# Where the shifted bias line is split, spread and laid out: in the first expert stage or in the second attention

### Which function is being tuned?

```python
def _L1_attn_ref(x, Wqkv, Wout, Wpos, coeffs):
    ...
    pos_feat = table[idx]                      # idx from |i - j| alone
    pos_bias = jnp.einsum('ijf,hf->hij', pos_feat, Wpos)
    qkv = jnp.einsum('bsd,ed->bse', x, Wqkv)
    q, k, v = jnp.split(qkv, 3, axis=-1)       # 16 heads of 8
    logits = jnp.einsum('bihd,bjhd->bhij', q, k) * scale + pos_bias[None]
    attn = jax.nn.softmax(logits, axis=-1)
    out = jnp.einsum('bhij,bjhd->bihd', attn, v).reshape(B, S, D)
    return jnp.einsum('bsd,ed->bse', out, Wout)
```

### Which lines change?

The split and the spread are taken out of experts b. In attention two, SyncE loads `line_d` and `pick`, GpSimd splits the line between the second gather and the second power, and SyncE writes the parts and brings them back in four transfers, behind the stacks of batch 0 and ahead of its first `tops`. The tile holds 224 instead of 256 columns for each head and lag class, so each row of 224 bf16 (448 bytes) is a piece of its own in DRAM. 3584 such pieces make one transfer (32 partitions x 112), 14336 all four. `load(at(1))`, which waits for the normed rows of batch 0 (`x2_ready`), now stands ahead of the transfers of `minus`, and TensorE waits for `minus_in` ahead of its first transpose instead of ahead of the scores. It waits for the whole line ahead of the first body.

```diff
--- before.py
+++ after.py
@@ -29,9 +29,6 @@
 HD = W // H
 DELTA = 2 * T - 1
 UPAD = 2 * P
-ARRAY = 32
-LINE_PARTS = 3
-LINE = H * DELTA * UPAD
 GROUP = T * P
 REGION = NB * N + GROUP
 BLOCKS = NB * N // GROUP + E
@@ -869,8 +866,6 @@
         chosen = sb("chosen", [P, NB * T])
         at_least = sb("at_least", [P, NB * T, E])
         its = sb("its", [P, NB * T, E])
-        whole = sb("whole", [P, LINE // P])
-        lparts = sb("lparts", [P, LINE_PARTS, LINE // P], BF16)
         x = [sb(f"x{i}", [P, T, W]) for i in range(4)]
         w = [sb(f"w{i}", [P, ALL]) for i in range(4)]
         xT = [sb(f"xT{i}", [P, GROUP]) for i in range(2)]
@@ -901,33 +896,6 @@
             for e in experts:
                 r = which(eng, fill, e, SPARE - GROUP)
                 eng.dma_start(rows_of(src, r), zeros[:]).then_inc(sem("fill_out"), 16)
-
-        def split_line(pool):
-
-            own = Own(pool, sem("pool_own"), sem("pool_passed"))
-            pool.dma_start(whole[:], io["line_d"].rearrange("h n -> (h n)").rearrange("(p n) -> p n", p=P)).then_inc(sem("whole_in"), 16)
-            pool.wait_ge(sem("whole_in"), 16)
-            for a in range(LINE_PARTS - 1):
-                own.did(nc.gpsimd.tensor_copy(lparts[:, a], whole[:]))
-                own.wait()
-                rest = whole[:] if a == 0 else lparts[:, 2]
-                own.did(nc.gpsimd.tensor_tensor(rest, whole[:], lparts[:, a], ALU.subtract))
-                own.wait()
-            pool.dma_start(io["lparts_d"].rearrange("a p n -> p a n"), lparts[:]).then_inc(sem("line_out"), 16)
-
-        def spread_line(pool):
-
-            pool.wait_ge(sem("line_out"), 16)
-            LAST = LINE - ARRAY
-            flat = keep.line[:].rearrange("r h d n -> r (h d n)")
-            PIECES = 4
-            for k in range(PIECES):
-                first, past = LINE // PIECES * k, min(LINE // PIECES * (k + 1), LAST)
-                for a in range(LINE_PARTS + 1):
-                    pool.wait_ge(sem("y_ps"), PIECES * k + a + 1)
-                    src = bass.AP(io["lparts_d"].tensor, a % LINE_PARTS * LINE + first, [[1, ARRAY], [1, past - first]])
-                    pool.dma_start(flat[ARRAY * a:ARRAY * (a + 1), first:past], src).then_inc(sem("line_in"), 16)
-            pool.wait_ge(sem("line_in"), 16 * PIECES * (LINE_PARTS + 1))
 
         with nc.Block() as block:
 
@@ -964,9 +932,6 @@
             def _(pool):
                 nc.gpsimd.memset(zeros[:], 0.0).then_inc(sem("zeros_ready"), 1)
                 nc.gpsimd.memset(ones8[:], 1.0).then_inc(sem("ones8_ready"), 1)
-                if not gated:
-                    split_line(pool)
-                    spread_line(pool)
 
             @block.vector
             def _(dve):
@@ -1125,6 +1090,7 @@
     ROWS_MAX = P - 2
     STACK = 16 * 2 * PARTS
     VC = HD + 1
+    ARRAY = 32
     TILES = G * T
     ALL = GROUPS * TILES
     SETS = ALL // G
@@ -1132,6 +1098,8 @@
     PER = TILES // 2
     LEAD = 2 * PER
     BANKS = 3
+    WIN = UPAD - ARRAY
+    LINE = H * DELTA * UPAD
 
     def sem(name):
         return g.sem(f"c_{name}")
@@ -1172,7 +1140,9 @@
         mT = sb("mT", [TILES, 2, P], BF16)
         pick = sb("pick", [P, ARRAY], BF16)
         pick_f = sb("pickf", [P, ARRAY])
-        line = keep.line
+        line = sb("line", [P, H, DELTA, WIN], BF16)
+        whole = sb("whole", [P, LINE // P])
+        lparts = sb("lparts", [P, PARTS, LINE // P], BF16)
         pT = [sb(f"pT{i}", [P, G, N]) for i in range(2)]
         oT = sb("oT", [P, N])
         rden = sb("rden", [P, T, G])
@@ -1315,16 +1285,24 @@
                 load(at(0))
                 for d, name in ((wq, "wq"), (wk, "wkk"), (wv, "wvv"), (wout, "wout"), (gw, "gw")):
                     sp.dma_start(d[:], io[name]).then_inc(sem("w_in"), 16)
-                sp.dma_start(pick_f[:], io["pick"]).then_inc(sem("pick_in"), 16)
+                sp.dma_start(whole[:], io["line_d"].rearrange("h n -> (h n)").rearrange("(p n) -> p n", p=P)).then_inc(sem("whole_in"), 16)
+                sp.dma_start(pick_f[:], io["pick"]).then_inc(sem("whole_in"), 16)
+                load(at(1))
                 sp.wait_ge(sem("minus_ready"), 1)
                 sp.dma_start(io["minus_d"].rearrange("r n -> (r n)").rearrange("(p n) -> p n", p=P), minus[:]).then_inc(sem("minus_out"), 16)
                 sp.wait_ge(sem("minus_out"), 16)
                 sp.wait_ge(sem("pad_ready"), 2)
                 sp.dma_start(kst[ROWS_MAX:P].rearrange("r h n -> r (h n)"), io["minus_d"]).then_inc(sem("minus_in"), 16)
-                load(at(1))
                 put_parts(at(0))
                 for j in range(GROUPS):
                     stack(at(0), j)
+                sp.wait_ge(sem("line_split"), 1)
+                sp.dma_start(io["lparts_d"].rearrange("a p n -> p a n"), lparts[:]).then_inc(sem("line_out"), 16)
+                sp.wait_ge(sem("line_out"), 16)
+                apart(sp, sem("sp_passed"))
+                for a in range(PARTS + 1):
+                    src = bass.AP(io["lparts_d"].tensor, a % PARTS * LINE, [[1, ARRAY], [UPAD, H * DELTA], [1, WIN]])
+                    sp.dma_start(line[a * ARRAY:(a + 1) * ARRAY].rearrange("r h d n -> r (h d) n"), src).then_inc(sem("line_in"), 16)
                 tops(at(0), 0)
                 bodies(sp, body)
                 store(at(NB - 1))
@@ -1357,9 +1335,20 @@
                             out=io["zs_d"], out_offset=bass.IndirectOffsetOnAxis(ap=slot[:, t:t + 1], axis=0),
                             in_=xs[:, t, :], in_offset=None).then_inc(sem("scat"), 16)
 
-                def selector():
-                    pool.wait_ge(sem("pick_in"), 16)
+                def split_line():
+
+                    pool.wait_ge(sem("whole_in"), 32)
                     nc.gpsimd.tensor_copy(pick[:], pick_f[:]).then_inc(sem("pick_ready"), 1)
+                    for a in range(PARTS - 1):
+                        ops.did(nc.gpsimd.tensor_copy(lparts[:, a], whole[:]))
+                        ops.wait()
+                        dst = whole[:] if a == 0 else lparts[:, 2]
+                        ins = nc.gpsimd.tensor_tensor(dst, whole[:], lparts[:, a], ALU.subtract)
+                        if a == 0:
+                            ops.did(ins)
+                            ops.wait()
+                        else:
+                            ins.then_inc(sem("line_split"), 1)
 
                 def body(s, on):
 
@@ -1378,7 +1367,7 @@
                     nc.gpsimd.memset(vst[k][:], 1.0).then_inc(sem("vst_ones"), 1)
                 power(1)
                 gather(at(1))
-                selector()
+                split_line()
                 power(2)
                 split(at(1), pool, nc.gpsimd, ops)
                 bodies(pool, body, ops, C_POOL)
@@ -1570,6 +1559,8 @@
                         others(s, p, on)
 
                 pe.wait_ge(sem("w_in"), 80)
+                pe.wait_ge(sem("pad_ready"), 2)
+                pe.wait_ge(sem("minus_in"), 16)
                 front_turn(at(0))
                 front_qk(at(0), 0)
                 front_qk(at(0), 1)
@@ -1579,13 +1570,12 @@
                 front_turn(at(1))
                 front_qk(at(1), 0)
                 front_qk(at(1), 1)
-                pe.wait_ge(sem("pad_ready"), 2)
-                pe.wait_ge(sem("minus_in"), 16)
                 for n in range(2 * LEAD):
                     scores(at(0), n)
                     if n == TILES + 2:
                         pe.wait_ge(sem("qk_taken"), 4)
                         tops_turn(at(0), 0)
+                pe.wait_ge(sem("line_in"), 64)
                 pe.wait_ge(sem("pick_ready"), 1)
                 bodies(pe, body)
                 s = at(NB - 1)
@@ -2087,7 +2077,6 @@
         keep.rows = sb("rows", [P, NB * T], U32)
         keep.bias = sb("bias", [P, H, DELTA, P])
         stage(attention_one)
-        keep.line = sb("spread_line", [P, H, DELTA, UPAD], BF16)
         if stages >= 2:
             stage(experts, "b", "xs_d", "ys_d", "wb", False)
         if stages >= 3:
```

### What does the profiler show before the change?

The page is one execution under the profiler, slowest core; times in us unless marked ns, Lnnn a source line. Parts: engine busy times, 40 slices in busy tenths (PEclk is TensorE's granted clock), DMA queues, the critical chain, the costliest instruction groups (busy, mean ns, idle before and its releaser), DMA issues. The chain is left out here.

```text
span 2441.7 us, 49267 instructions
## 1 busy us (share of the span) xinstructions
PE 2019.2 (83%) x15436; PEld 1039.5 (43%) x15436; DVE 1503.8 (62%) x4598; ACT 1079.1 (44%) x2723; POOL 811.0 (33%) x829
## 2 busy tenths in 40 slices
PE   7488887786485998898899889889888989769886
PEld 5255565555353233333333333333333333336553
DVE  6377888887213766766676676567567767333266
ACT  3355556553132354454454445445444545422221
POOL 5557888886101111112112201212120120000166
PEclk9788999998697799999999999999999999879999
DMA  2331101100593211111111111111111111044332
GB/s 74 108 141 33 35 30 34 34 30 31 173 256 117 70 58 43 58 57 57 39 55 60 41 54 57 58 40 62 53 52 40 59 51 36 15 157 165 114 95 86
DMA packets 96985, 172.81 MB, mean 71 GB/s; under 512 B 17366, under 2 KB 45030, under 8 KB 96246
## 3 DMA queue, kind: packets, MB, share of 16 engines
q1 hardware_dynamic: 86536, 143.49, 18.0%
q0 software_dynamic: 9072, 24.41, 3.5%
q10 hardware_dynamic: 1152, 2.10, 0.2%
HBM read 118.25 MB, written 59.04 MB: 73 GB/s over the span
## 5 line engine op out<-in xcount | busy, mean ns | idle before, releaser
L1609 ACT ACTIVATE c_pT<-c_u 128x512 f32<-128x512 f32 x1024 | 574.5, 596 | 664.0 <-PE c_u L1416 664.0
L1739 DVE CUSTOM_DVE_ANT_0 c_sums<-c_s,bias 128x512 f32<-128x512 f32 x1024 | 664.6, 686 | 327.5 <-PE c_s L1398 297.2
L1398 PE MATMUL c_s<-c_kst,c_qst 126*128 126x512 bf16 x1024 | 336.3, 397 | 91.2 <-DVE c_tops L1739 77.9
L1416 PE MATMUL c_u<-spread_line,c_pick 128*32 128x512 bf16 x4096 | 322.6, 392 | 0.0
L1430 PE MATMUL c_o<-c_pT,c_vst 128*32 128x256 f32 x4096 | 316.8, 387 | 0.6 <-ACT c_pT L1609 0.5
L1408 PE MATMUL c_u<-c_qst,c_kst 128*128 128x512 bf16 x1024 | 313.5, 387 | 0.2 <-ACT c_pT L1609 0.2
L1356 POOL DMA_INDIRECT zs_d<-c_xs,c_slot x64 | 63.3, 988 | 486.1 <-DVE c_slot L1801 469.6
L1398 PEld LDWEIGHTS c_s<-c_kst,c_qst 126*128 126x128 bf16 x1024 | 88.0, 101 | 250.1 <-DVE c_tops L1739 166.2
L508 ACT ACTIVATE v<-a_bank,gain 128x64 f32<-128x64 f32 x768 | 166.3, 345 | 54.0 <-DVE vp L721 53.9
L1430 PEld LDWEIGHTS c_o<-c_pT,c_vst 128*32 128x32 f32 x4096 | 125.1, 112 | 111.1 <-issue 9.3
L374 PE MATMUL a_bank<-wv,xT 128*128 128x512 f32 x256 | 153.7, 686 | 19.1 <-ACT v L508 15.2
(11 more groups left out here) (266 smaller groups left out, 2970.7 us busy)
## 6 DMA issues: line engine op xcount, KB each, us to landing
c_kst<-parts_d SPq DMA_DIRECT2D x192, 96.0 KB
c_qst<-parts_d SPq DMA_DIRECT2D x192, 96.0 KB
parts_d<-c_parts SPq DMA_DIRECT2D x32, 384.0 KB, 3.3
d_w<-in_wd SPq DMA_DIRECT2D x24, 384.0 KB, 3.2
b_w<-in_wb SPq DMA_DIRECT2D x24, 321.0 KB, 4.4
bias_d<-line_d SPq DMA_DIRECT2D x16, 448.0 KB
bias<-bias_d SPq DMA_DIRECT2D x1, 7168.0 KB, 21.8
b_x<-xs_d SPq DMA_DIRECT2D x24, 256.0 KB, 3.3
```

What stands on the lines that cost most here:

```text
L1398: nc.tensor.matmul(s_ps[bank_of(n)][:], qst[0:ROWS_MAX, h, t * P:(t + 1) * P], kst[0:ROWS_MAX, h, :], start=True, stop=True).then_inc(sem( ...
L1416: mm = nc.tensor.matmul(u_ps[bank_of(n)][ARRAY * k:ARRAY * (k + 1), :].rearrange("k (t q) -> k t q", t=T), pick[:], line[:, G * j + i, T - ...
L1609: nc.scalar.activation(pT[n // G % 2][:, n % G, :], u_ps[bank_of(n)][:], ACT.Exp).then_inc(sem("exp_done"), 1)
L1739: v.tensor_tensor_reduce(sums[n % 2][:], s_ps[bank_of(n)][:], bias, 1.0, -3.0e38, ALU.add, ALU.max, top_s[j % 2][:, k:k + 1]).then_inc(sem ...
```

### What were the times without the change?

| | before |
|---|---|
| median of 3 executions | 2441.17 us (2438.68 to 2443.51) |
| the profiled execution: its own time | 2443.51 us |
| its span in the profile | 2441.7 us |
| TensorE matmul busy | 2019.2 us, 83% |
| VectorE busy | 1503.8 us, 62% |
| ScalarE busy | 1079.1 us, 44% |
| GpSimd busy | 811.0 us, 33% |
| mean DMA traffic | 71 GB/s, 172.81 MB |
| TensorE clock granted, mean | 0.929 of full speed |

### Faster or slower?

The edit cost 0.87% of the run time.

The changed kernel takes 2461.67 us (2459.34 to 2465.8) against 2440.68 us, a ratio of 1.0087 with a 95% interval of 1.0069 to 1.0104: 21 us slower, 17 to 25 us by the interval (four executions of each).

The account below looks back on a forecast made before the run. Experts b was taken as bound by transfers, the head of attention two as a chain with nothing else for TensorE. The sum was 2441 + 32.6 (late first body) - 15 (experts b), about 2459 us, range 2446 to 2477.

Parts of the forecast that it names:

- experts b without the 16 pieces: Experts b, held to be bound by transfers while the line is spread: removing 16 pieces gives back about 15 us.
- constant rows ahead of TensorE's first transpose: Head of attention two: constant rows now go behind the load of batch 1, so the first transposes come 5.8 us later.
- the split line written to DRAM: Head of attention two, behind the stacks: the parts, after stacks issued by 809.3 us, land near 812, priced at 2.75 us.
- the four transfers of the line: Head of attention two, after the parts land: 6.42 MB in 448-byte pieces take 33 us, estimated between 24 and 48 us.
- the row maxima behind them: Head of attention two: the tops queue behind the line and need another 6.3 us before the first body.
- first body late, against before: Attention two: the first body starts near 851 us instead of 818.8 us, 32.6 us late.
- from the first matmul of the line to the end: Bodies of attention two onward: later bodies cannot win the delay back, as TensorE is busiest there; no further change counted.
- The strongest way to the other side: Line moves at about 400 GB/s in 16 us, experts b gives back 22 us: about 2435 us; chance of faster 0.09.

### Why was the prediction right, and where its terms were off?

The forecast was a slower kernel at 2459 us; it measured 2461.67 us, 21 us slower than before (ratio 1.0087, 1.0069 to 1.0104). The main cause is the one that was named: the line of the position bias now comes in at the head of attention two, where TensorE has nothing else to do. TensorE stands still for 35.0 us there until the last of four transfers has landed, and the head of the stage, from its first load to the first matmul that reads the line, grew from 58.1 to 99.4 us. The first expert stage, rid of the same traffic, gave back only 19.2 us. That the sum came so close is in part luck. Two terms were too small by 9.4 and 4.3 us and one was missing, two others were off by 4.6 and 4.2 us the other way, and the errors cancelled:

| step | forecast, us | measured, us |
|---|---|---|
| experts b without the 16 pieces | -15 | -19.2 |
| constant rows ahead of TensorE's first transpose | +5.8 | +5.8 (14.6 to 20.4 us after the first load) |
| the split line written to DRAM | 2.75 | 12.2 |
| the four transfers of the line | 33 | 37.3 |
| the row maxima behind them | 6.3 | 1.7 |
| first body late, against before | +32.6 | +41.7 |
| from the first matmul of the line to the end | 0 | +2.0 |

**Experts b.** The step was that this stage was bound by its transfers, 5.07 us a block with a piece beside it and 4.04 us without. It holds. In the changed kernel TensorE is busy 40.00 of 40 us in the middle of the stage, where it was busy 33.33, and the DMA share fell from 0.89 to about 0.65. With 16 transfers of 448 KB put back, into a tile that nothing reads and without GpSimd's split of the line, the time from the first to the last of the 24 blocks went from 90.2 to 115.6 us (109.4 in the kernel before). The saving was undersized mostly because the late blocks, taken as the pace without pieces, were not quite the free pace: with the transfers gone the 24 blocks follow each other at 3.92 us on average (90.2 us over 23 steps), not 4.04.

**The constant rows.** That the load of batch 1, which waits for normed rows, now stands ahead of two short transfers for which TensorE waits, was priced at 5.8 us. With that order alone undone, the first transposes came at 14.6 us again and the head took 92.6 instead of 99.4 us. Of the 6.8 us, 5.4 were this delay, still there when the parts were written. A delay at the start of a chain was handed on nearly in full, because all that follows it, the copies of q and k, the parts and the line, is issued in order by one engine.

**The write of the parts.** This was the step that failed most. The write of the split line to DRAM was taken for 2.75 us, from a short transfer with nothing ahead of it; it took 12.2 us. Moved ahead of the 24 transfers that stack the copies of q and k, the same write landed in 2.1 us, so it had been waiting behind them. Yet the head lost only 0.5 us by that, since the line's transfers then stood behind the stacks themselves and took 49.2 us instead of 37.3. Ahead of an idle TensorE the queue of transfers was the chain, and moving one link ahead of another in it changed nothing. The stacks keep only part of the transfer engines busy: the DMA share was 0.39 from 785 to 797 us in the changed kernel and 0.20, at 78 GB/s, from 807 to 809 us. With the write moved, the share was still 0.22 from 820 to 825 us, though the line had been issued since 806 us. Three of sixteen engines would be 0.19, and the outermost count in the source of half the stacks is 3; that three engines hold up all that is behind is argued from these figures, and no run changes the stacks. The Trainium skill, DMA: Bandwidth & Descriptors, section on queues, rings and completion order, states that each transfer engine takes the transfers of one issuing queue in ring order; the 49.2 us and the share of 0.22 agree with that.

**The four transfers.** The forecast was 33 us, between 24 and 48 us, argued from 512-byte pieces that moved at 152 GB/s with the transfer engines half busy. The size was near the measured 37.3 us, the reason was wrong, so that much is luck. The pieces taken for comparison were copies from DRAM to DRAM, which write no partitions at all. With unbroken rows of 57,280 bytes instead of 448-byte pieces the transfers took the same 37.3 us, for an eighth more bytes; with rows not shifted by two bytes, 37.3 us; issued by two engines at once, 37.1 us. With as many bytes as in the unbroken rows written into all 128 partitions by each transfer, from one list of 128 rows, they took 20.7 us, the wait of TensorE fell from 35.5 to 18.6 us and the head from 99.9 to 83.5 us. So the time was set by the span of 32 partitions that each transfer wrote: a mean of 172 GB/s in pieces and 197 in rows, against 354 (406 to 414 in windows of 5 us) over 128 partitions. The Trainium skill, SBUF — State Buffer, section on the DMA port swizzle, states that partitions 0 to 31 reach 8 of 16 ports and measures 189 GB/s for them at 1 MiB; the means of 172 and 197 GB/s agree with about half the full rate. Its section on issuing two DMAs to hit both halves measures a gain of only 6%; here the gain was 0.2 of 37.3 us, and the trace agrees that it hardly helps.

**The row maxima.** The first body also waits for the row maxima of the scores. They were thought to need two full trips behind the line, 6.3 us. Their first transfer was already in the queue behind the line, and the second could be issued 0.2 us after the line had landed, so only the second showed, 1.7 us.

**The bodies.** Behind the head one body of work follows per batch. The 2.0 us beyond the first body were not in the sum. After the wait the granted clock of TensorE is still 0.50, the 1.2 GHz level, and the matmuls reach their short duration later: a group of eight that reads the line takes 1.04 us at 851.02 and again at 853.82, and 0.62 us at 856.49, where before the change it took 1.04 us at 820.19 and 0.62 us at 822.97 already. One more group runs slow, and from the start of the first group to that of the third it is 5.5 us instead of 4.3. That is 1.2 us; the rest of the 2.0 us is not explained, and no run tried either.

The strongest way to the other side had been the line at 400 GB/s. That is a real rate of this chip (402 GB/s for a load of the bias into all partitions, 406 for the line cut that way), but not one that the transfers into 32 partitions reached.

### What carries over to other kernels?

A transfer that is moved from a busy stage to the head of the next one is paid nearly in full if the first engine there waits for it; compare what the crowded stage really loses (19 us of 135 here) with the bare length of the transfer at the new place (37 us, and 12 us more in the queue ahead of it). Price a load by the number of partitions that each transfer writes and by the outermost count of its source before looking at the size of its pieces. And price a short transfer by what is queued ahead of it, not by its own length.

### What did the runs show of the hardware that was not expected?

- Transfers into 32 partitions moved 172 GB/s on average in 448-byte pieces (DMA share 1.18) and 197 GB/s in whole rows (0.93 from 821 to 859 us); transfers into 128 partitions moved 354 GB/s on average and 406 GB/s in a window at a share of 1.00. A DMA share near 1 is therefore no sign that the full rate is reached. The Trainium skill, DMA: Bandwidth & Descriptors, gives 512 bytes as the smallest piece for the full rate; the 448-byte pieces, slower per byte than the rows, agree with that, though far more was lost by the 32 partitions.
- The same number of bytes into 128 partitions, written as 4 parts of 32 rows, kept the DMA share at 0.25, moved 72 GB/s in an early window and 108 GB/s, 27 GB/s for each engine in use, in a late one, and took 83.3 us against 20.7 us for one list of 128 rows. The Trainium skill, DMA: Bandwidth & Descriptors, section on why a DMA increments its semaphore by 16, states that a transfer is split over the largest number of engines up to 16 that divides the outermost counts of both sides; four for a count of 4 agrees.
- A write of 168 KB took 12.2 us from issue to the next step behind 24 transfers of 96 KB and 2.1 us ahead of them.
- A rate read from a short window can mislead when packets are long. Rows of 57 KB were booked in lumps of 0.92 MB every 4.4 us, so neighbouring windows of 5 us read 185 and 321 GB/s while the pace never changed.
